# Hashed attention of a fused four-layer kernel: score rounds of eight heads in four PSUM banks, two fixed banks for the hash logits

## The chip, the cores and the metric

The kernel runs on one core of a Trainium2 chip. The metric is the device time of one execution in microseconds (us). The kernel before takes 2997.41 us, the median of three runs from 2996.24 to 2998.95. About 0.2% (6 us) is what a measurement of this kernel can tell from no change.

## The reference

Four transformer layers follow each other, each an attention and a feed-forward part with residual and layer norm. Input is 4096 tokens of 128 features (16 sequences of 256), all in float32. The change touches only the fourth attention, cut here to what matters:

```
Q, K, V = heads(Wq), heads(Wk), heads(Wv)             # 16 heads of 8 features
projK   = K @ planes_T                                # 8 tables of 4 bits per head
logitsK = tanh(projK) / scale @ protos_T              # 8 tables x 16 corners
probsK  = softmax(logitsK, axis=corner)               # = 128 buckets per head
bucket_K = probsK^T @ K;  bucket_V = probsK^T @ V
attn = softmax(Q @ bucket_K^T / sqrt(8))              # over 128 buckets
out  = (attn @ bucket_V) @ Wo^T + bo
```

## The kernel before

`build` runs eight phases one after the other; the fourth attention is phase 6, `lsh_attention` (L1219). It works on 16 sequences; two make a group of 512 tokens, which is the unit of loads, residual, norm and stores. PSUM is one tensor `bank` of 8 banks of 512 float32 columns.

The order of work is written out by hand: each of the five engines runs over the same list of sections (n, step), n from -4 to 20 and step 0 to 3, and at each does its share for several sequences at once (a software pipeline). In section n of the kernel before:

- for sequence n+4, step 1: `hashes` (projK in transposed form, then a tanh on ScalarE), and `keys_values` for its group at step 2;
- for sequence n+3, one *unit* a step (one unit is 128 tokens x 8 heads x 128 buckets): `logits` on TensorE, `corner_max` on VectorE, `turn_cmax` (a transpose), `cmax_copy` on ScalarE, `lower_logits` (TensorE subtracts the maximum), `corner_exps` on ScalarE, `corner_sums` on VectorE, `weigh_corners` on GpSimd. `logits` of a unit is at a step's end, the rest in the next step;
- for sequence n+2: `sum_buckets` (steps 1, 2), `sums_copy`, `turn_sums` and `buckets_out` (step 3);
- for sequence n+1: `turn_keys`, `keys_copy`, `key_heads` (step 0);
- for sequence n: `query_scores`, four heads a step, and their `maxima` on VectorE; `shifts` at step 3;
- for sequence n-1: `turn_shift` (step 1), `key_scores`, four heads a step (steps 1, 2, 3 and the next 0), and their `exps` on ScalarE;
- for sequence n-2: `weigh` (step 3), the sum over values;
- for sequence n-3: `weighed_out`, `turn_o` (step 1), `attended`, `turn_att`, `att_copy` (step 3);
- for group g at section 2g+5: `output` and `residual` (step 1), `norm` (step 2), `turn` and `store` at step 0 of the next.

Banks 0 to 5 are three slots of two banks (L1247 to L1280). Every use of a slot (a pair of query heads, a pair of key heads, a unit, hash, kv, project, output, turn) takes the next slot in turn, and `vacated` (L1421) makes TensorE wait for the reader of the use three entries earlier. A pair of heads takes 256 of the 512 columns of each of its two banks. Bank 6 holds sums over buckets or values. Bank 7 (`MISC`) holds all small transposes in one fixed order (`misc`), each waiting for the reader of the one before.

The order on TensorE within a step is: `query_scores`, `sum_buckets`, `turn_cmax`, `lower_logits`, `weigh`, `turn_sums`, hash, kv, project, `output`, `turn`, `turn_keys`, `turn_shift`, `key_scores`, `logits`, `turn_o`, `turn_att`.

Of the kernel before, what the change touches and what calls it, by code (L numbers as in the profile page):

```python
# [5 lines left out]
ALU = mybir.AluOpType  # L6
# [7 lines left out]
P = 128  # L14
SEQ = 256
# [1203 lines left out]
def lsh_attention(core, name, wq, wk, wkv, wo, bo, planes, protos, temp):  # L1219
# [7 lines left out]
    heads_of = lambda pair: QUADS[pair // 2][2 * (pair % 2):2 * (pair % 2) + 2]  # L1227
    row_of = lambda h: 32 * (h // 4)
    O_BANK, MISC = 6, 7
    SCALE = float(DH) ** -0.5  # L1230
    UNITS, PROBS, VALUES, KEYS = 5, 6, 5, 3
    out_section = lambda g: 2 * g + 5
# [3 lines left out]
    output_at = {(out_section(g), 1): g for g in range(groups)}  # L1236
    turn_at = {(out_section(g) + 1, 0): g for g in range(groups)}
# [5 lines left out]
    def keys_at(n, step):  # L1243
        seq, quad = (n - 2, 3) if step == 0 else (n - 1, step - 1)
        return (seq, quad) if is_seq(seq) else None

    slots, misc = [], []  # L1247
    for n, step in sections:
        unit_before = unit_at(n, step - 1) if step else unit_at(n - 1, 3)
        if is_seq(n):  # L1250
            slots += [("q", n, 2 * step), ("q", n, 2 * step + 1)]
        if unit_before is not None:
            misc.append(("unit", unit_before))
        if step == 3 and is_seq(n + 2):
            misc.append(("sums", n + 2))
        if hash_at(n, step) is not None:
            slots.append(("hash", hash_at(n, step), 0))
        if kv_at(n, step) is not None:
            slots.append(("kv", kv_at(n, step), 0))
        if project_at(n, step) is not None:  # L1260
            slots.append(("project", project_at(n, step), 0))
        if (n, step) in output_at:
            slots.append(("output", output_at[n, step], 0))
        if (n, step) in turn_at:
            slots.append(("turn", turn_at[n, step], 0))
        if step == 0 and is_seq(n + 1):
            misc.append(("keys", n + 1))
        if step == 1 and is_seq(n - 1):
            misc.append(("shift", n - 1))
        if keys_at(n, step):  # L1270
            seq, quad = keys_at(n, step)
            slots += [("k", seq, 2 * quad), ("k", seq, 2 * quad + 1)]
        if unit_at(n, step) is not None:
            slots.append(("unit", unit_at(n, step), 0))
        if step == 1 and is_seq(n - 3):
            misc.append(("o", n - 3))
        if step == 3 and is_seq(n - 3):
            misc.append(("att", n - 3))
    slot_of = {entry: n % 3 for n, entry in enumerate(slots)}
    slot_before = {entry: slots[n - 3] for n, entry in enumerate(slots) if n >= 3}  # L1280
    misc_before = {entry: misc[n - 1] for n, entry in enumerate(misc) if n}

    with ExitStack() as ctx:
# [42 lines left out]
        prob = sb("prob", [P, PROBS, 4, SEQ])  # L1326
# [10 lines left out]
        first_bank = lambda entry: 2 * slot_of[entry]  # L1337
        MASKS = 3

        with nc.Block() as block:  # L1340
# [23 lines left out]
            def _(pool):  # L1364
# [16 lines left out]
                def key_heads(n):  # L1381
                    pool.wait_ge(keys_out, n + 1)
                    if n >= KEYS:
                        pool.wait_ge(k_made, 8 * (n - KEYS + 1))
# [17 lines left out]
                for n, step in sections:  # L1402
                    if (n, step) in output_at:
                        norm_root(output_at[n, step])
                    unit = unit_at(n, step - 1) if step else unit_at(n - 1, 3)
                    if unit is not None:
                        weigh_corners(unit)
                    if step == 0 and is_seq(n + 1):
                        key_heads(n + 1)
# [4 lines left out]
            def _(pe):  # L1414
# [6 lines left out]
                def vacated(entry):  # L1421
                    if entry not in slot_before:
                        return
                    kind, n, part = slot_before[entry]
                    if kind == "q":
                        pe.wait_ge(maxed, 8 * n + part + 1)
                    elif kind == "k":
                        pe.wait_ge(expd, 8 * n + part + 1)
                    elif kind == "unit":
                        pe.wait_ge(corner_exp, n + 1)  # L1430
                    elif kind == "hash":
                        pe.wait_ge(hash_out, 2 * n + 2)
                    elif kind == "kv":
                        pe.wait_ge(kv_out_a, n + 1)
                        pe.wait_ge(kv_out_v, n + 1)
# [14 lines left out]
                def hashes(n):  # L1450
                    g, s = n // 2, n % 2
                    b = first_bank(("hash", n, 0))
                    pe.wait_ge(xg_in[g % 2], 16 * (g // 2 + 1))
                    vacated(("hash", n, 0))
                    for c in range(4):
                        last = pe.matmul(bank[:, b + c // 2, c % 2 * SEQ:(c % 2 + 1) * SEQ], wkp[:, c * P:(c + 1) * P],
# [5 lines left out]
                def keys_values(g):  # L1462
                    b = first_bank(("kv", g, 0))
                    vacated(("kv", g, 0))
                    for t in range(TILES):
                        last = pe.matmul(bank[:, b + t // 2, (t % 2) * SEQ:(t % 2 + 1) * SEQ],
# [4 lines left out]
                def project(g):  # L1471
                    vacated(("project", g, 0))
                    pe.matmul(bank[:, first_bank(("project", g, 0)), :], wqs[:], core.xg[:, g % 2, 8:], start=True,
                              stop=True).then_inc(projected, 1)

                def logits(unit):
                    seq, t, half = unit // 4, unit % 4 // 2, unit % 2
                    b = first_bank(("unit", unit, 0))
                    vacated(("unit", unit, 0))
                    if unit % 4 == 0:  # L1480
                        pe.wait_ge(hash_out, 2 * seq + 2)
                    for c in range(4):
                        for k in range(2):
                            e = 2 * half + k
                            last = pe.matmul(bank[:, b + k, c * P:(c + 1) * P],  # L1485
# [10 lines left out]
                def lower_logits(unit):  # L1496
                    b = first_bank(("unit", unit, 0))
                    pe.wait_ge(cmax_out, unit + 1)
                    for k in range(2):
                        last = pe.matmul(bank[:, b + k, :], cmax_t[32 * k:32 * k + 32, unit % 2, :],  # L1500
# [4 lines left out]
                def sum_buckets(seq, t):  # L1505
# [3 lines left out]
                    if t == 0:  # L1509
# [3 lines left out]
                        if seq >= 5:  # L1513
                            pe.wait_ge(o_out, seq - 4)
# [22 lines left out]
                def query_scores(n, quad):  # L1537
                    g, s = n // 2, n % 2
                    if quad == 0:
                        pe.wait_ge(q_out, g + 1)  # L1540
                        pe.wait_ge(kz_made, n + 1)
                    pairs = [("q", n, 2 * quad), ("q", n, 2 * quad + 1)]
                    places = [(h, first_bank(entry) + e) for entry in pairs for e, h in enumerate(heads_of(entry[2]))]
                    for entry in pairs:
                        vacated(entry)
                    for t in range(2):
                        for i, (h, b) in enumerate(places):
                            row = row_of(h)
                            last = pe.matmul(bank[:, b, t * P:(t + 1) * P],
# [1211 lines left out]
```

## Time and profile before

| | us |
|---|---|
| median of three runs | 2997.41 |
| the profiled execution | 3005.65 |
| its span | 3003.9 |
| phase 6 in it (2069 to 2677) | 608 |
| first to last query scores (2156.7 to 2640.3) | 484 |
| eleven full sections, n = 2 to 12 (2214.95 to 2593.78) | 378.8 |

Times of the trace are read from the span's start. The other seven phases are the same in both kernels. "Granted clock" is the share of 2.4 GHz that the throttle let TensorE have: 1.00 is 2.4 GHz and 0.50 is 1.2 GHz. A duration printed for a group of matmuls runs to the modelled end of the last one; the next group starts somewhat earlier, so that a cost on TensorE is best read from start to start.

### The profile page before, as it was taken

To read this page: it belongs to the slowest core of one execution; us is meant where nothing else is said; L and a number is where in the kernel's file an instruction comes from. 1 tells how busy PE (TensorE), PEld (TensorE's weight loads), DVE (VectorE), ACT (ScalarE), POOL (GpSimd) and SP (SyncE) were. 2 spreads that over 40 slices of the span, in tenths; PEclk is the share of its full clock that TensorE was granted. 3 is DMA by queue.
4 is the path that set the end of the run, shared out by engine and by line. 5 is a ranking of instruction groups with operands and counts; after the bars stand their busy time and mean duration, and the time that the engine had idled before them with its cause. 6 is when DMAs were issued, how large, how long until landed. Compare 5 with 4: busy or idle time off the path is not lost. (4 is left out here: it accounts for less than half of the span.)

```text
span 3003.9 us, 53047 instructions
## 1 busy us (share of the span) xinstructions
PE 2335.6 (78%) x21008; PEld 1801.7 (60%) x21008; DVE 1454.2 (48%) x3504; ACT 884.9 (29%) x1488; POOL 524.3 (17%) x763
## 2 busy tenths in 40 slices
PE   4887887999959989798896666076778877868887
PEld 2665556878746666587785544044555655547676
DVE  3555544444444444356654544833565566542333
ACT  0333332332213333323331111022233333344443
POOL 1343430000021121000000000611333233200000
PEclk8999997999979999799997666588687788779999
DMA  3000000000010000100001010321000000010000
GB/s 111 5 23 23 19 19 29 29 15 28 21 67 5 30 23 20 39 15 29 22 20 66 29 42 23 117 84 56 4 8 5 15 19 12 19 39 11 21 21 18
DMA packets 48406, 90.26 MB, mean 30 GB/s; under 512 B 6848, under 2 KB 12491, under 8 KB 47182
## 3 DMA queue, kind: packets, MB, share of 16 engines
q1 hardware_dynamic: 27854, 55.97, 5.3%
q10 hardware_dynamic: 20352, 31.46, 2.9%
q8 instruction: 144, 2.36, 0.3%
q14 instruction: 56, 0.46, 0.0%
HBM read 22.41 MB, written 2.10 MB: 8 GB/s over the span
## 5 line engine op out<-in xcount | busy, mean ns | idle before, releaser
L1131 DVE TENSOR_REDUCE a_smax<-bank 128x2 f32<-128x320 f32 (+2 forms) x512 | 232.6, 518 | 240.1 <-PE bank L867 240.1
L352 PE MATMUL bank<-wide,m_hid 128*128 128x128 f32 x2048 | 284.6, 284 | 54.2 <-DVE m_hid L485 54.0
L352 PEld LDWEIGHTS bank<-wide,m_hid 128*128 128x128 f32 x2048 | 274.3, 198 | 83.4 <-DVE m_hid L485 65.3
L485 DVE TENSOR_TENSOR m_hid<-m_silu,bank 128x512 f32<-128x512 f32 x256 | 176.0, 688 | 290.3 <-PE bank L344 247.8
L402 ACT ACTIVATE m_silu<-bank 128x512 f32<-128x512 f32 x256 | 153.2, 598 | 496.1 <-PE bank L344 496.0
L1021 ACT ACTIVATE a_prob<-bank 128x768 f32<-128x768 f32 (+1 forms) x256 | 179.9, 755 | 380.8 <-PE bank L902 380.7
L174 POOL TENSOR_TENSOR var_eps<-meanvar,eps 128x4 f32<-128x4 f32 x40 | 8.0, 199 | 1353.4 <-DVE meanvar L154 1353.4
L342 PE MATMUL bank<-m_x_hi,m_w_hi 128*128 128x512 f32 x512 | 230.7, 451 | 1.6 <-DVE m_x_lo L426 1.6
L343 PE MATMUL bank<-m_x_lo,m_w_hi 128*128 128x512 f32 x512 | 210.0, 410 | 0.0
L344 PE MATMUL bank<-m_x_hi,m_w_lo 128*128 128x512 f32 x512 | 208.5, 407 | 0.0
L896 PE MATMUL bank<-a_qf,a_kz 32*128 32x160 f32 (+2 forms) x2048 | 134.7, 353 | 63.9 <-DVE a_smax L1131 62.1
L1378 POOL TENSOR_TENSOR a_corner<-a_corner,a_csum 128x1024 f32<-128x1024 f32 x64 | 123.6, 1931 | 328.3 <-DVE a_csum L1832 328.3
L896 PEld LDWEIGHTS bank<-a_qf,a_kz 32*128 32x128 f32 x2048 | 88.6, 194 | 94.2 <-issue 85.4
L849 PE MATMUL bank<-a_masks,identb 128*128 128x160 bf16 x1024 | 105.7, 237 | 39.0 <-DVE a_smax L1131 30.3
L1830 DVE TENSOR_REDUCE a_csum<-a_corner 128x64 f32<-128x1024 f32 x64 | 78.1, 1220 | 109.3 <-ACT a_corner L1687 109.3
L867 PE MATMUL bank<-a_kz,a_qf 32*128 32x160 f32 (+2 forms) x2048 | 118.9, 348 | 0.0
L1823 DVE TENSOR_REDUCE a_cmax<-bank 128x64 f32<-128x1024 f32 x64 | 78.0, 1218 | 79.2 <-PE bank L1485 79.2
L344 PEld LDWEIGHTS bank<-m_x_hi,m_w_lo 128*128 128x128 f32 x512 | 101.6, 198 | 23.1
L849 PEld LDWEIGHTS bank<-a_masks,identb 128*128 128x128 bf16 x1024 | 71.6, 99 | 70.3 <-DVE a_smax L1131 43.6
L342 PEld LDWEIGHTS bank<-m_x_hi,m_w_hi 128*128 128x128 f32 x512 | 103.2, 202 | 15.4 <-DVE m_x_lo L426 1.7
L921 PE MATMUL bank<-a_prob,a_vpad 128*32 128x160 f32 (+2 forms) x2048 | 108.6, 332 | 2.5 <-POOL a_prob L761 2.2
L343 PEld LDWEIGHTS bank<-m_x_lo,m_w_hi 128*128 128x128 f32 x512 | 102.3, 200 | 12.9
(377 smaller groups left out, 4697.3 us busy)
## 6 DMA issues: line engine op xcount, KB each, us to landing
xg<-x_feat SPq DMA_DIRECT2D x64, 256.0 KB, 2.3
xr<-x_tok SPq DMA_DIRECT2D x64, 256.0 KB, 2.3
x_tok<-xn ACTq DMA_DIRECT2D x56, 256.0 KB, 2.4
x_feat<-xnf ACTq DMA_DIRECT2D x56, 256.0 KB, 2.4
wide<-in_m_w SPq DMA_DIRECT2D x6, 1024.0 KB, 6.9
f_wst<-in_f_up SPq DMA_DIRECT2D x9, 512.0 KB, 4.0
f_wst<-in_f_down SPq DMA_DIRECT2D x9, 512.0 KB, 4.9
wide<-in_f_h SPq DMA_DIRECT2D x2, 1024.0 KB, 8.4
```

Of the source, the lines that this page charges most:

```text
L342: pe.matmul(to, hi, x_hi[:, u], start=True, stop=False)
L343: pe.matmul(to, hi, x_lo[:, u], start=False, stop=False)
L344: return pe.matmul(to, lo, x_hi[:, u], start=False, stop=True)
L352: last = pe.matmul(bank[:, DOWN + e % 2, t * P:(t + 1) * P], hid[:, f % 2, t * P:(t + 1) * P], w2[:, f, :], start=(f % FT == 0 and t == 0) ...
L402: act.activation(silu[:, f % 2, :], bank[:, UP1 + f % 2, :], ACT.Silu).then_inc(silu_done, 1)
L485: dve.tensor_tensor(hid[:, f % 2, :], silu[:, f % 2, :], bank[:, UP3 + f % 2, :], ALU.mult).then_inc(hid_done, 1)
L849: pe.matmul(bank[:, b, c + m0:c + m0 + mask.shape[1]], core.identb[:], mask, start=(r == 0), stop=False, skip_group_check=True)
L867: last = pe.matmul(bank[:, b, c:c + width], qf[row:row + 32, g % 2, s * SEQ + tile * P:s * SEQ + (tile + 1) * P], kz[row:row + 32, g % 2, ...
L896: pe.matmul(bank[:, b, c:c + width], kz[row:row + 32, g % 2, h % 4, s * SEQ + tile * P:s * SEQ + (tile + 1) * P], qf[row:row + 32, g % 2, ...
L1021: act.activation(prob[:, pair % 4, :, 0:nk], bank[:, b:b + 2, 0:nk], ACT.Exp).then_inc(expd, 1)
L1131: last = dve.tensor_reduce(smax[:, s, qt, h:h + 5:4], bank[:, b:b + 2, c:c + keys], AX_X, ALU.max)
L1378: pool.tensor_tensor(tile, tile, csum[:, unit % 2].unsqueeze(2).to_broadcast([P, 64, 16]), ALU.mult).then_inc(weighted, 1)
```

## The change

`ROUNDS` replaces the pairs. Query and key scores now come in two rounds of eight heads per sequence: queries at steps 0 and 2, keys of sequence n-1 at steps 1 and 3, each round in banks 0 to 3, bank r for the two heads of row group r, so that a bank's 512 columns are full. The number of matmuls and their shapes stay. `exps` reads two whole banks (128x1024) instead of two half ones (128x512): 64 instructions instead of 128. `maxima` reads one whole bank instead of two halves, as many as before. Units have banks 4 and 5 for themselves, so `logits` waits for `corner_exps` of the unit before; hash, kv, project, output and turn use banks 0 and 1 between the rounds. The tail of a sequence (`weigh`, `turn_o`, `attended`, `turn_att`, and the group's output and turn) comes up to one section earlier. The order on each engine is rewritten.

```diff
+    ROUNDS = tuple(tuple((r, e, QUADS[2 * part + e][r]) for e in range(2) for r in range(4)) for part in range(2))
+    U_BANK, O_BANK, MISC = 4, 6, 7
-    UNITS, PROBS, VALUES, KEYS = 5, 6, 5, 3
+    UNITS, PROBS, VALUES, KEYS = 5, 3, 5, 3        # prob tiles now hold eight heads
-    hash_at = lambda n, step: n + 4 if step == 1 and is_seq(n + 4) else None
-    kv_at = lambda n, step: group_at(n + 4) if step == 2 else None
-    project_at = lambda n, step: group_at(n + 2) if step == 3 else None
+    output_at = {(2 * g + 4, 1): g for g in range(groups)}
+    turn_at = {(2 * g + 4, 3): g for g in range(groups)}
+    hash_at = lambda n, step: n + 4 if step == 2 and is_seq(n + 4) else None
+    kv_at = lambda n, step: group_at(n + 4) if step == 0 else None
+    project_at = lambda n, step: group_at(n + 1) if step == 0 else None
+    query_at = lambda n, step: (n, step // 2) if step % 2 == 0 and is_seq(n) else None
+    keys_at = lambda n, step: (n - 1, step // 2) if step % 2 and is_seq(n - 1) else None
...
                 def logits(unit):
-                    vacated(("unit", unit, 0))
+                    if unit:
+                        pe.wait_ge(corner_exp, unit)
...
                 def query_scores(n, part):
+                    for b in range(4):
+                        vacated(("q", n, part), b)
                     for t in range(2):
+                        for r, e, h in ROUNDS[part]:
+                            row = 32 * r
+                            last = pe.matmul(bank[:, r, e * SEQ + t * P:e * SEQ + (t + 1) * P],
...
TensorE, order within a step:
+                        query_scores(*query_at(n, step))
+                        key_scores(*keys_at(n, step))
+                        turn_cmax(unit_last(n, step))
+                        lower_logits(unit_last(n, step))
+                        keys_values(kv_at(n, step))
+                        project(project_at(n, step))
+                        output(output_at[n, step])
+                        hashes(hash_at(n, step))
+                        turn(turn_at[n, step])
+                        turn_keys(n + 1)            # step 0
+                        weigh(n - 2)                # step 0
+                        turn_shift(n - 1)           # step 0
+                        turn_o(n - 2)               # step 1
+                        sum_buckets(n + 2, step - 1)  # steps 1, 2
+                        turn_sums(n + 2)            # step 3
+                        turn_att(n - 2)             # step 3
+                        logits(unit_at(n, step))
...
ScalarE:
+                        weighed_out(n - 2)          # step 1
+                        cmax_copy(unit_last(n, step))
+                        exps(*keys_at(n, step), 0)
+                        corner_exps(unit_last(n, step))
+                        exps(*keys_at(n, step), 1)
+                    (values_copy, query_out, hash_tanh, store, keys_copy, shift_copy)
+                        sums_copy(n + 2)            # step 2
+                        att_copy(n - 2)             # step 3
...
VectorE:
+                        corner_max(unit_last(n, step))
+                            maxima(*query_at(n, step), b)   # b = 0 to 3
+                        shifts(n)                   # step 2
+                        attended(n - 2)             # step 2
+                        corner_sums(unit_last(n, step))
+                        values_copy(kv_at(n, step))
+                        buckets_out(n + 2)          # step 3
+                        residual(output_at[n, step])
+                        norm(output_at[n, step - 1])
```

The entries of `MISC` in step 3 are now the unit's maximum, then the sums of sequence n+2, then the attention of n-2, one directly behind the other on TensorE. On GpSimd `norm_root` moves behind `weigh_corners` and `key_heads` of its step.

## Rows read from the trace of the kernel before

**Rows 1.** The windows: per stretch, busy us of each engine, granted clock, DMA share, GB/s.
```profile
2069.00:2156.00 87.00, 60.17 (x404) 40.51 (x406) 38.56 (x55) 23.49 (x39) 22.17 (x17) 0.62 0.06 22
2215.00:2594.00 379.00, 306.25 (x3469) 213.40 (x3472) 220.06 (x331) 143.98 (x264) 123.12 (x102) 0.80 0.04 12
2423.00:2449.00 26.00, 19.43 (x263) 14.18 (x260) 15.90 (x22) 12.14 (x24) 9.35 (x8) 1.00 0.06 22
2411.00:2421.00 10.00, 6.74 (x63) 3.36 (x59) 7.14 (x10) 1.87 (x4) 3.16 (x2) 0.55 0.01 2
```
**Rows 2.** The waits, 2214 to 2594: total, times, longest.
```profile
PE bank L1494 <- DVE a_cmax L1823: 16.3, 22, 2.6
...
PE bank L1571 <- ACT a_corner L1687: 12.7, 13, 1.1
```
**Rows 3.** Timeline, TensorE, section 8: start, us, group of instructions, idle before it.
```profile
2434.54 1.97 PE L1456 MATMUL bank<-xg,a_wkp 128*128 128x256 f32 x8 [1.21 <-ACT a_corner L1687]
...
2436.88 0.71 PE L1571 MATMUL bank<-a_qf,a_kz 32*128 32x256 f32 x8
...
2437.69 1.05 PE L1485 MATMUL bank<-a_protos_bd,a_hashed 32*128 32x128 f32 x16
2438.67 0.66 PE L1604 MATMUL bank<-ident,a_ot 128*128 128x128 f32 x4
2439.26 0.73 PE L1549 MATMUL bank<-a_kz,a_qf 32*128 32x128 f32 x16
2439.91 1.07 PE L1520 MATMUL bank<-a_corner,a_kv 128*16 128x128 f32 x32
2440.91 0.30 PE L1494 MATMUL bank<-ident,a_cmax 128*64 128x128 f32 x1
2441.56 0.50 PE L1500 MATMUL bank<-a_lower,a_cmax_t 32*128 32x512 f32 x2 [0.35 <-ACT a_cmax_t L1680]
```
**Rows 4.** Timeline, ScalarE and VectorE on one unit, section 7, and one pair of maxima.
```profile
2381.43 1.28 DVE L1848 TENSOR_REDUCE a_smax<-bank 128x4 f32<-128x512 f32 x2
...
2382.76 1.02 ACT L1687 ACTIVATE a_corner<-bank 128x1024 f32<-128x1024 f32 x1 [0.60 <-PE bank L1500]
2383.82 1.22 DVE L1830 TENSOR_REDUCE a_csum<-a_corner 128x64 f32<-128x1024 f32 x1 [1.10 <-ACT a_corner L1687]
...
2385.07 0.55 DVE L1832 RECIPROCAL a_csum<-a_csum 128x64 f32<-128x64 f32 x1
...
2387.91 1.23 DVE L1823 TENSOR_REDUCE a_cmax<-bank 128x64 f32<-128x1024 f32 x1 [1.95 <-PE bank L1485]
```
**Rows 5.** Timeline, VectorE: one residual (first and last), one norm, one bucket copy.
```profile
2403.06 0.69 DVE L1870 TENSOR_TENSOR acc<-bank,xr 128x512 f32<-128x512 f32 x1 [2.83 <-PE bank L1620]
...
2404.70 0.38 DVE L1877 BATCH_NORM_AGGREGATE meanvar<-stats 128x2 f32<-128x6 f32 x4
...
2411.35 2.69 DVE L1886 TENSOR_SCALAR xn<-acc,meanvar,rstd 128x128 f32<-128x128 f32 x4
...
2421.66 0.28 DVE L1842 COPY a_vpad<-bank 128x128 f32<-128x128 f32 x1
```
**Rows 6.** Timeline, TensorE: the stall behind that norm, weigh after it, weigh elsewhere.
```profile
2415.23 0.42 PE L1494 MATMUL bank<-ident,a_cmax 128*64 128x128 f32 x1 [2.54 <-DVE a_cmax L1823]
...
2416.72 3.64 PE L1593 MATMUL bank<-a_prob,a_vpad 128*32 128x256 f32 x32
...
2609.87 1.93 PE L1593 MATMUL bank<-a_prob,a_vpad 128*32 128x256 f32 x32
```
**Rows 7.** Timeline of the start of the phase: the same reduction in two steps.
```profile
2100.51 1.16 DVE L1823 TENSOR_REDUCE a_cmax<-bank 128x64 f32<-128x1024 f32 x1
...
2106.10 1.16 DVE L1823 TENSOR_REDUCE a_cmax<-bank 128x64 f32<-128x1024 f32 x1
```
**Rows 8.** Timeline of the end: the last sequence's turn and the last store.
```profile
2663.02 1.06 PE L1604 MATMUL bank<-ident,a_ot 128*128 128x128 f32 x4
...
2674.73 0.54 ACTq L1719 DMA_DIRECT2D x_feat<-xnf  x1
```

More of the change, by code:

```diff
@@ L1248, in lsh_attention @@
+    query_at = lambda n, step: (n, step // 2) if step % 2 == 0 and is_seq(n) else None
+    keys_at = lambda n, step: (n - 1, step // 2) if step % 2 and is_seq(n - 1) else None
+    entries, misc = [], []
     for n, step in sections:
[L1249 to L1253, printed above, removed]
+        if query_at(n, step):
+            entries.append((("q",) + query_at(n, step), range(4)))
+        if keys_at(n, step):
+            entries.append((("k",) + keys_at(n, step), range(4)))
+        if unit_last(n, step) is not None:
+            misc.append(("unit", unit_last(n, step)))
+        if kv_at(n, step) is not None:
+            entries.append((("kv", kv_at(n, step), 0), range(2)))
+        if project_at(n, step) is not None:
+            entries.append((("project", project_at(n, step), 0), range(1)))
+        if (n, step) in output_at:
+            entries.append((("output", output_at[n, step], 0), range(1)))
+        if hash_at(n, step) is not None:
+            entries.append((("hash", hash_at(n, step), 0), range(2)))
+        if (n, step) in turn_at:
+            entries.append((("turn", turn_at[n, step], 0), range(1)))
+        if step == 0 and is_seq(n + 1):
+            misc.append(("keys", n + 1))
+        if step == 0 and is_seq(n - 1):
+            misc.append(("shift", n - 1))
+        if step == 1 and is_seq(n - 2):
+            misc.append(("o", n - 2))
@@ L1266, in lsh_attention @@
[L1266 to L1278, printed above, removed]
@@ L1279, in lsh_attention @@
-    slot_of = {entry: n % 3 for n, entry in enumerate(slots)}
-    slot_before = {entry: slots[n - 3] for n, entry in enumerate(slots) if n >= 3}
+        if step == 3 and is_seq(n - 2):
+            misc.append(("att", n - 2))
+    before, holder = {}, {}
+    for entry, banks in entries:
+        for b in banks:
+            before[entry, b] = holder.get(b)
+            holder[b] = entry
     misc_before = {entry: misc[n - 1] for n, entry in enumerate(misc) if n}
@@ L1402, in _ @@
                 for n, step in sections:
+                    if unit_last(n, step) is not None:
+                        weigh_corners(unit_last(n, step))
+                    if step == 0 and is_seq(n + 1):
+                        key_heads(n + 1)
                     if (n, step) in output_at:
                         norm_root(output_at[n, step])
[L1405 to L1409, printed above, removed]
                     if (n + 1, step) in output_at:
@@ L1574, in key_scores @@
                         pe.wait_ge(shift_out, n + 1)
-                    for i, (h, b) in enumerate(places):
-                        row = row_of(h)
-                        last = pe.matmul(bank[:, b, 0:SEQ], spread[row:row + 32, h % 4, :], shift[row:row + 32, s, :],
+                    for r, e, h in ROUNDS[part]:
+                        row = 32 * r
+                        last = pe.matmul(bank[:, r, e * SEQ:(e + 1) * SEQ], spread[row:row + 32, h % 4, :], shift[row:row + 32, s, :],
                                          start=False, stop=True, skip_group_check=True)
-                        if i % 2:
+                        if e and r % 2:
@@ L1906, in _ @@
                         norm(output_at[n, step - 1])
-                    if unit_at(n, step) is not None:
-                        corner_max(unit_at(n, step))
-                    if step == 3 and is_seq(n):
-                        shifts(n)
 def ternary_ffn(core, name, w, out=None):
```

259 lines of the change are left out of this document (99 added, 160 removed).

## The prediction

> **What bounds the kernel now.** I read the windows first, then the waits, then the timeline. Seven phases are untouched, so only phase 6 counts (608 us of the span). The eleven full sections, n = 2 to 12, take 379 us, 34.4 us each, with TensorE busy 306 us (27.8 a section) against 220, 144 and 123 for VectorE, ScalarE and GpSimd [rows 1]. So TensorE sets the pace, idle for the other 6.6 us a section, and at a mean granted clock of 0.80; in one 26 us stretch it had 1.00. The waits name its two idle places: it waits for `corner_max` and, in front of the next user of a slot, for `corner_exps` [rows 2]. The timeline shows why. The third slot in turn was last a unit's, so key scores, hash or kv stand 1.2 us until the unit's exponential is done [rows 3].
>
> **TensorE's work, which stays.** All matmuls remain. At full clock, from start to start [rows 3]: logits 1.0 to 1.1, say 1.1; four query heads 0.65, so a round 1.3; four key heads with their shift 0.8, so a round 1.5 to 1.6; `turn_cmax` to `lower_logits` 0.65, of which 0.35 idle; lower 0.43 (its printed 0.50 less the overlap); a set of four 128-column matmuls 0.6 (`turn_o`; taken too for `turn_shift`, `turn_sums`, turn; output 0.9, being two passes); hash 1.8 to 1.9; kv the same; project half, 0.95; `sum_buckets` 1.0; `weigh` 1.9 [rows 6]; the small transposes 0.2 to 0.4. One section: 4 x (1.1 + 0.3 + 0.43) + 2.6 + 3.0 + 1.9 + 0.5 + 0.2 + 2.0 + 1.8 + 0.55 + 0.6 + 0.4 = 20.9, and every other section kv, project, output and turn, 4.2: on average 23.0. The trace has 27.8 busy. The 4.8 between are the price of the half clock (with a few tenths of modelled ends).
>
> **The change, step by step at full clock.** I follow each new step from the start of the logits that end the step before. Other prices [rows 4]: `corner_max` 1.23, corner exponential 1.02, sums with reciprocal 1.77, one bank of maxima 0.64 (a pair 1.28; half banks or whole, 512 columns either way). The new `exps` of 128x1024 does not occur; the corner exponential has its shape and function, so 1.02, with 1.2 (two of the old 0.6) as upper end and 0.9 as lower. Residual 2.0, norm 2.7, both bucket copies 0.5 [rows 5].
>
> Step 0: logits 1.1, query round to 2.4; `corner_max` is done at 2.4, so the 0.2 to 0.6 of waiting in front of `turn_cmax` go. Lower ends at 3.5 and the corner exponential at 4.7, beneath kv or project: the 1.2 us wait goes too. Odd sections: project 0.95, keys 0.2, weigh 1.9, shift 0.5: 7.1. Even: kv instead: 8.1.
> Step 1: key round to 2.6, lower to 3.7. ScalarE does half of `exps` first (3.2 to 4.2), then the corner exponential, to 5.2. Odd: `turn_o` and `sum_buckets` reach 5.3. Even: output in bank 0 waits for that half to 4.3: 6.8. The added exponential lies beside TensorE's own work; without it, it would cost up to 1.0.
> Step 2: VectorE ends step 1's sums at 7.05 and, in even sections, the residual at 9.1, so `corner_max` starts late. Odd: lower ends at 4.1, hash and `sum_buckets` to 6.9. Even: 7.5.
> Step 3, odd: key round, lower to 3.7, `turn_sums` to 4.2. Then **a new wait**. `turn_att` needs bank 7, which is free only after `buckets_out`, and that stands on VectorE behind `corner_sums`, behind the corner exponential, behind half of `exps`: 3.2 + 1.0 + 1.0 + 1.8 + 0.5 = 7.6. TensorE idles 3.4 us, with the next logits queued behind; `corner_max`, and all of the next step, wait for those. Step 3 is 8.0. In the kernel before, key scores and logits stood between the two. Even: the norm, now last in step 2 on VectorE, ends 4.0 into step 3, so `corner_max` ends at 5.2, lower at 6.35, exponentials at 7.9, bucket copies at 10.2: 10.7.
> The wait's bounds: 0, if the copies came before the sums, and 3.4 as worked out; nothing in the order allows less, so I take 3.4.
>
> Sums: odd 7.1 + 5.3 + 6.9 + 8.0 = 27.3; even 8.1 + 6.8 + 7.5 + 10.7 = 33.1; mean 30.2, of which 7.2 idle. So the idle time is not less than the 6.6 of now. It is gathered in one place instead of being spread in pieces of 0.35 to 1.2 over every step.
>
> **The clock** decides the sign. After a 2.5 us stall the granted clock over 10 us is 0.55, and `weigh`, 1.5 us later, takes 3.64 instead of 1.93 [rows 1, 6]: one long stall costs about 2.9 us (1.7 on weigh, 1.2 on the work around it). The stretch at 1.00 holds 19.4 us busy in 26 [rows 1]; new steps 0 and 1, and step 2 in odd sections, are idle for less than a sixth. So I charge one such loss a section: 30.2 + 2.9 = 33.1, 1.3 less than now. Ends for this charge: 1.0 (the clock low only while TensorE stands anyway) and 4.8 (as now).
>
> Edits at nothing: `exps` in 64 instead of 128 instructions saves at most 0.1 us a round on ScalarE, which is busy 38%; kv and hash copies, `store`, and GpSimd's `norm_root` behind `weigh_corners` (1.9 us at most) lie beside TensorE's work. `prob` in three buffers of eight heads waits for a weigh of the section before. SP's loads are released by `projected` and `kv_done`; group g's project comes half a section or so later, with over 60 us until the data is needed. The stores move up with the tail on ScalarE's queue, and nobody waits for them but the end.
>
> **The start.** With units alone, a step is now VectorE's round of 5.6 us [rows 7] at a mean clock of 0.62 [rows 1]. New logits wait for the corner exponential: 1.16 + 0.42 + 0.35 + 0.85 + 1.05 at half clock is 3.8, and logits at half clock 2.1: 5.9. Twelve steps lose 0.3 each, 3.6. Kv now stands ahead of the first hash in the same banks: 1.9. Sum +5.5. Sections 0 and 1 have no `turn_att`; 0.
>
> **The end.** From section 13 (2593.8) to the last store (2675.3) is 81.5 us [rows 8]. New: with no units, rounds alternate in the same banks: query 1.3, four maxima 2.6, keys 1.5, two exponentials 2.1, hand-overs 0.15, so 7.65 for half a sequence. Section 13 17.3 (its first step has a unit), 14 15.3, half of 15 7.65, 2 for half clock: 42.3. Then from the start of the last query round: with its maxima 3.95; keys and two exponentials 3.65 (7.6); weigh of sequence 14 and the shift 2.45 (10.05); the last two key rounds, the first waiting 0.5 for the shift's copy, with their exponentials to 16.6; group 6's turn, held by its norm, and `turn_att` to 17.8; the last weigh with its copy to 20.3, up to 22 at half clock, say 21.2; and from `turn_o` to the store the 12.3 of now [rows 8]: 33.5. Sum 75.8, so 6 less: the output one section earlier removes little but the wait of the last `turn_o` for group 6.
>
> **Sum:** -1.3 x 11 = -14.3, +5.5, -6: about -15. The profiled execution (3005.65) would come to 2990.5; the median is 8.2 below it, so 2982.
>
> **A rule of the Trainium skill** speaks against the change: Perfetto Trace Analysis, section Optimizing Tensor Performance, has independent matmul groups rotate through different PSUM banks so that reading one overlaps the next group's matmuls; here the three-slot rotation goes and all rounds share four banks. Rival D is that rule.
>
> **Rivals.**
> B, slower: the clock stays as it is now, since the stall in step 3 (3.4 us, and two of 2.5 in even sections) brings it down each time. Place: from `turn_att` on. Price 4.8 instead of 2.9: 35.0 a section, +0.6 x 11 - 0.5 = +6; if step 0 (7.6 us of work) and step 3 run wholly at half, another 1 each section, +17: 3003 to 3014. It decides from 4.2 us a section on, where the gain is gone. For it: 0.80 with idle pieces no longer than 2.6. Against: the stretch at 1.00 with as much idle.
> C, much faster: the charge is 1.0: 31.2, -3.2 x 11 - 0.5 = -36: 2962.
> D, slower: the evacuation of a round is not covered in full sections either: two round trips of 7.65 and the other 17.4 of TensorE in a row make 32.7, with 2.9 for the clock 35.6: +1.2 x 11 - 0.5 = +13: 3010. Against: between rounds stand 3 us or more of other TensorE work.
> E, no change: the charge is 3.7 to 4.7 us; gathering the idle time gains nothing. The banks are split as said, but the waits only move: 2992 to 3003.
>
> **How the numbers follow.** Forecast (2970 to 2991) 0.42, C 0.13: faster 0.55. E: within 0.2% (6 us, about what a measurement of this kernel can tell from no change) 0.14. B 0.23, D 0.08: slower 0.31. The range reaches over half of C and B: 2957 to 3010.
>
> **What would show it.** The wait of TensorE for the corner exponential ahead of scores and hash (12.7 us and its like) gone; a wait of `turn_att` for the bucket copy (L1842's counterpart) of about 3 us, 11 times; a section of 33 us, alternating short and long; `exps` at 1.0 us; the granted clock of the full sections 0.85 to 0.90. Wrong it would be if the clock were below 0.80, if `turn_att` did not wait, or if key rounds waited for maxima in full sections.

## The result, and the profile after

| | before | after |
|---|---|---|
| median of four runs, us (before: the three of above and one more) | 2996.82 | 3033.41 |
| lowest to highest, us | 2983.82 to 2998.95 | 3026.87 to 3038.31 |
| profiled execution, us (span) | 3005.65 (3003.9) | 3038.31 (3036.6) |
| first setup matmul of phase 6 to the first query scores | 80.0 | 88.9 |
| sections 0 and 1 | 58.2 | 59.9 |
| eleven full sections, n = 2 to 12 (one) | 378.8 (34.4) | 410.7 (37.3) |
| section 13 to the last store | 81.5 | 85.3 |

The ratio of after to before is 1.0123, interval 1.0091 to 1.0156. The forecast was 2982, the range ended at 3010, so the prediction was wrong in sign and the result lies outside its range. Phase 6 took 46.3 us more (8.9 + 1.7 + 31.9 + 3.8); the seven untouched phases were 13.5 us shorter in this execution (9.2 ahead of phase 6, 4.4 behind it), and the spans differ by 32.7. The program ahead of phase 6 is the same in all kernels here, and from one execution to the next it took 2055 to 2077 us.

The windows of after, one row for the full sections and one for the start (columns as in [rows 1]):

```profile
2216.34:2627.07 410.73, 310.68 (x3480) 220.67 (x3480) 223.19 (x349) 136.44 (x222) 124.60 (x104) 0.75 0.04 13
...
2067.00:2156.40 89.40, 64.67 (x410) 42.07 (x412) 37.04 (x45) 21.99 (x36) 21.64 (x14) 0.63 0.02 6
```

Against [rows 1] the busy time of TensorE is nearly the same, 310.7 for 306.2, at 0.75 of the clock for 0.80. Idle it is 100.0 us, 9.1 a section, for 6.6. Where it waits is in the waits of after in the same stretch (total, times, longest), against [rows 2]:

```profile
PE bank L1486 <- DVE a_att L1843: 46.8, 11, 4.5
PE bank L1599 <- DVE a_vpad L1822: 27.6, 11, 3.2
PE bank L1491 <- ACT a_cmax_t L1664: 15.3, 44, 0.3
PE bank L1486 <- DVE a_cmax L1803: 5.5, 22, 0.7
PE bank L1606 <- ACT a_prob L1719: 2.6, 5, 0.5
```

The waits for the unit's exponential are gone, as meant. In the kernel before they were four rows with 35.2 us in all, the 12.7 of [rows 2] and these:

```profile
PE bank L1456 <- ACT a_corner L1687: 12.1, 10, 1.2
PE bank L1466 <- ACT a_corner L1687: 5.6, 5, 1.1
PE bank L1629 <- ACT a_corner L1687: 4.8, 4, 1.2
```

Two new waits stand in their place, once a section each, the two first rows of after, with 74.4 us in all. The second was priced in the prediction. The first, the larger, is in no step of it. Its timeline in after, section 6, step 2, VectorE and TensorE together:

```profile
2384.25 1.19 DVE L1803 TENSOR_REDUCE a_cmax<-bank 128x64 f32<-128x1024 f32 x1
...
2385.36 2.47 DVE L1828 TENSOR_REDUCE a_smax<-bank 128x4 f32<-128x512 f32 x4
...
2387.96 0.35 DVE L1842 RECIPROCAL a_den<-bank 128x32 f32<-128x32 f32 x1
...
2388.34 0.42 DVE L1843 TENSOR_TENSOR a_att<-bank,a_den 128x256 f32<-128x256 f32 x1
...
2388.91 0.39 PE L1486 MATMUL bank<-ident,a_cmax 128*64 128x128 f32 x1 [4.50 <-DVE a_att L1843]
```

The unit's maximum was ready at 2385.4. But `turn_cmax` (L1486) writes into bank 7, whose last user was `turn_o` of step 1, and bank 7 is free only when `attended` (L1842, L1843) has read it. The changed VectorE order puts `attended` behind the four maxima of the query round and the shifts. So TensorE, with lower, hash, bucket sums and logits queued behind, stands until 2388.9.

The next stretch shows what follows. First the priced wait, in step 3 of the same section, on VectorE and TensorE:

```profile
2399.61 1.22 DVE L1810 TENSOR_REDUCE a_csum<-a_corner 128x64 f32<-128x1024 f32 x1 [2.52 <-ACT a_corner L1670]
...
2401.48 0.28 DVE L1822 COPY a_vpad<-bank 128x128 f32<-128x128 f32 x1
...
2401.90 0.66 PE L1599 MATMUL bank<-ident,a_att 128*128 128x128 f32 x2 [2.02 <-DVE a_vpad L1822]
...
2409.92 3.64 PE L1580 MATMUL bank<-a_prob,a_vpad 128*32 128x256 f32 x32
```

and the windows of after over the same 40 us, in four pieces:

```profile
2384.00:2394.00 10.00, 5.15 (x38) 3.39 (x34) 7.12 (x16) 2.12 (x4) 2.25 (x4) 0.66 0.00 0
2394.00:2404.00 10.00, 6.88 (x99) 5.45 (x92) 5.20 (x8) 4.79 (x8) 3.30 (x2) 0.80 0.15 54
2404.00:2414.00 10.00, 9.65 (x80) 5.02 (x76) 5.48 (x7) 2.04 (x4) 3.25 (x4) 0.52 0.14 52
2414.00:2424.00 10.00, 6.86 (x130) 5.53 (x128) 6.06 (x8) 3.86 (x6) 3.99 (x4) 0.99 0.01 2
```

Behind the second stall, TensorE is busy 9.65 us of 10 at a granted clock of 0.52, the 1.2 GHz level, and `weigh` takes 3.64 us where it takes 1.93 at full clock [rows 6]. The piece after that has 0.99. This is so in about every second section: of the eleven uses of `weigh` in the full sections of after, five take 3.64 us and four 1.93 or 1.94, and the two between stand at the ends.

### The profile page after: what moved, and what is told of

Read it like the earlier page. It is cut to its first block and busy times, and to the rows that moved or that the text cites. A ratio compares the mean times of both kernels' runs of the same rounds, so it can differ in the third digit from the quotient of the medians.

```text
span 3036.6 us, 52925 instructions
## 1 busy us (share of the span) xinstructions
PE 2337.3 (77%) x21008; PEld 1806.3 (59%) x21008; DVE 1451.5 (48%) x3504; ACT 875.3 (29%) x1424; POOL 525.7 (17%) x763
## 5 line engine op out<-in xcount | busy, mean ns | idle before, releaser
L342 PEld LDWEIGHTS bank<-m_x_hi,m_w_hi 128*128 128x128 f32 x512 | 102.9, 201 | 15.3 <-DVE m_x_lo L426 1.7
```

The costliest lines, as they stand in the source:

```text
L342: pe.matmul(to, hi, x_hi[:, u], start=True, stop=False)
```

## The experiments

All but the last are edits of the kernel after or, where said, of the kernel before; the diffs are shortened. The ratio is to the kernel before on the same chip, as recorded, which isn't exactly the quotient of the two medians (for e2 that would be 1.0022); a section is the mean of n = 2 to 12 in the profiled execution.

| kernel | median us | ratio and interval | section us | clock there |
|---|---|---|---|---|
| before | 2992.08 (beside e1 to e4), 2996.05 (e5 to e8), 2994.09 (e9 to e11) | 1 | 34.4 | 0.80 |
| e1_att | 2991.12 | 0.9988 (0.9965 to 1.0011) | 33.6 | 0.80 |
| e2_bucket | 2998.54 | 1.0004 (0.9978 to 1.0030) | 34.3 | 0.80 |
| e3_both | 2960.46 | 0.9879 (0.9851 to 0.9907) | 31.1 | 0.83 |
| e4_filler | 2993.82 | 1.0003 (0.9974 to 1.0033) | 34.2 | 0.88 |
| e5_att_filler | 2952.60 | 0.9868 (0.9833 to 0.9904) | 30.1 | 0.95 |
| e6_norm | 2944.69 | 0.9831 (0.9794 to 0.9869) | 29.4 | 0.86 |
| e7_corner | 2965.99 | 0.9915 (0.9882 to 0.9948) | 31.0 | 0.84 |
| e8_both_filler | 2938.63 | 0.9819 (0.9783 to 0.9855) | 29.5 | 0.92 |
| e9_norm_filler | 2942.06 | 0.9833 (0.9776 to 0.9891) | 29.3 | 0.92 |
| e10_before_filler | 2996.25 | 1.0017 (0.9984 to 1.0051) | 35.1 | 0.80 |
| e11_after_again | 3032.59 | 1.0150 (1.0089 to 1.0211) | 37.3 | 0.75 |

### e1, e2 and e3: the two waits, one by one and together

e1_att moves `attended` to the head of step 2 on VectorE:

```diff
                 for n, step in sections:
+                    if step == 2 and is_seq(n - 2):
+                        attended(n - 2)
...                  (corner_max, maxima, shifts)
-                    if step == 2 and is_seq(n - 2):
-                        attended(n - 2)
```

e2_bucket moves the bucket copies of step 3 in front of the unit's sums:

```diff
+                    if step == 3 and is_seq(n + 2):
+                        buckets_out(n + 2)
...                  (corner_sums, values_copy)
-                    if step == 3 and is_seq(n + 2):
-                        buckets_out(n + 2)
```

e3_both has both edits.

> The changed kernel with one edit: on VectorE, attended(n-2) of step 2 comes first in the step instead of behind corner_max, four maxima and shifts. Theory W (the waits on bank 7 are the loss): in the changed kernel turn_cmax idles 46.8 us for the attention's read of bank 7 in 11 sections. With attended first it waits only for corner_max, so a section falls from 37.3 by about 3 us (2.5 of maxima and 0.2 of shifts leave the chain, and some clock): the kernel is 30 to 45 us faster than the changed one, about 2990 to 3003. Rival S (a slow clock is the loss, the wait only its cover): the idle time moves to the next wait, under 12 us gained, 3020 or more. Rival V (VectorE's order is the bound): attended ahead of corner_max makes corner_max later by 0.8 in each such step, which eats a quarter of the gain: 10 to 25 us gained.

> The changed kernel with one edit: on VectorE, buckets_out of step 3 comes ahead of corner_sums instead of behind. Theory W: turn_att, which idles 28.3 us for the bucket copy, waits no more (lower ends, turn_sums, copies 0.5: about 1 us later at most), so 2 to 2.5 us a section: 22 to 35 us faster than the changed kernel, 2998 to 3011. Rival S: under 10 us gained, since the next wait takes its place (logits for corner_exps at most 1 us later). Both agree on the row: the wait of turn_att for the bucket copy goes under 10 us.

> The changed kernel with both edits (attended first in step 2, buckets_out ahead of corner_sums in step 3). Theory W: the two gains add, 55 to 75 us under the changed kernel, 2958 to 2978 and so 20 to 38 us below the kernel before; a full section 31.5 to 32.5 us, granted clock of the full sections above 0.80. Rival S: the sum is less than two thirds of the two single gains, 2985 or more, and the clock stays at 0.75.

Measured, the windows of e1, e2 and e3 over the full sections, in this order:

```profile
2212.12:2582.17 370.05, 298.60 (x3480) 214.40 (x3480) 222.77 (x349) 136.35 (x222) 124.51 (x104) 0.80 0.04 15
```
```profile
2215.83:2592.91 377.08, 296.91 (x3483) 214.99 (x3480) 223.95 (x347) 135.59 (x222) 122.56 (x103) 0.80 0.04 14
```
```profile
2216.23:2557.84 341.61, 287.57 (x3474) 206.52 (x3474) 222.17 (x347) 135.69 (x222) 122.56 (x103) 0.83 0.05 16
```

e1 takes 3.7 us from a section and e2 3.1; e3, with both, takes 6.3. The two gains add to within 0.5 us, so each wait cost its own part and neither hid behind the other. The section of e3 is shorter than the 31.5 to 32.5 expected. In e1 the wait for `a_att` is gone and `turn_cmax` waits for its own maximum instead:

```profile
PE bank L1486 <- DVE a_cmax L1803: 23.6, 33, 1.8
```

and in e2 `turn_att` waits 0.7 at most:

```profile
PE bank L1599 <- DVE a_vpad L1822: 7.4, 11, 0.7
```

The step left out of the prediction (e1's) thus costs about 1.4% of the kernel, from 1.0123 to 0.9988, a little more than the 1.2% by which the change was slower. The wait that the prediction did price costs 1.2% (1.0004 in e2). Undoing either one brings the kernel level with before, and neither alone makes it faster. With both gone it is 1.2% faster than the kernel before; which part of the change (packing, unit banks, tail, order) gives this, no run tells.

The windows also say how the gains are made up. Per section, with idle the section less the busy time, and the filler that is explained below taken out of the busy time (its sum is from the trace):

| | section | idle | filler | TensorE's own work | clock |
|---|---|---|---|---|---|
| before | 34.4 | 6.6 | | 27.8 | 0.80 |
| after | 37.3 | 9.1 | | 28.2 | 0.75 |
| e1 | 33.6 | 6.5 | | 27.1 | 0.80 |
| e2 | 34.3 | 7.3 | | 27.0 | 0.80 |
| e3 | 31.1 | 4.9 | | 26.1 | 0.83 |
| e4 | 34.2 | 7.8 | 2.1 | 24.3 | 0.88 |
| e5 | 30.1 | 5.4 | 2.3 | 22.4 | 0.95 |
| e6 | 29.4 | 4.2 | | 25.2 | 0.86 |

The own work is the same matmuls in all of them, so its differences are the clock. Of e1's 3.7 us, 2.6 are idle time and 1.1 the clock; of e2's 3.1 us, 1.8 and 1.3.

### e4 and e5: is it the stall, or the clock behind it?

e4_filler leaves every wait of after and puts matmuls that nobody reads into bank 6, just in front of the waiting `turn_att`:

```diff
+                    if step == 3 and is_seq(n - 2) and is_seq(n + 3):
+                        for i in range(8):
+                            pe.matmul(bank[:, O_BANK, 0:P], core.ident[:], core.ident[:], start=True, stop=True)
                     turn_att
```

e5_att_filler is e1 with this filler.

> The changed kernel with eight matmuls (128x128x128 float32) of no use into bank 6 in front of turn_att in step 3 of sections 2 to 12; they stand in the stall of 2 to 3.2 us and change no output. They take 1.2 us at full clock and 2.4 at half, beneath the stall. Theory C (the stall brings the clock down and this costs up to 2.9 us in the next step): the clock of the full sections rises from 0.75 to 0.80 or more and the kernel is 10 to 25 us faster than the changed one. Rival N (the granted clock does not depend on this stall): clock 0.75 and the same time within 6 us, or up to 8 us slower where the filler outlasts the stall.

> The changed kernel with attended first in step 2 and the eight filler matmuls in front of turn_att in step 3; the wait for the bucket copy stays. It stands beside the kernel with both waits gone (section 31.1 us, clock 0.83). Theory C (what the stall in step 3 costs is the clock behind it, and the stall's own time little): time within 10 us of the kernel with both edits, so 0.3% either way of a ratio of 0.988, a section 30.5 to 31.5 us, clock 0.90 or more. Rival W (the stall's own 2 to 3 us a section count in full): slower than the kernel with both edits by 15 to 30 us, a section of 32.5 us or more.

Timeline of e4, TensorE in step 3 of section 7, and then its row of waits for the bucket copy:

```profile
2414.63 1.95 PE L1649 MATMUL bank<-ident 128*128 128x128 f32 x16
...
2417.80 0.41 PE L1599 MATMUL bank<-ident,a_att 128*128 128x128 f32 x2 [1.23 <-DVE a_vpad L1825]
```
```profile
PE bank L1599 <- DVE a_vpad L1825: 8.5, 10, 1.4
```

The eight float32 matmuls show as sixteen passes of 2 us in all, where 1.2 was expected. `turn_att` doesn't come earlier by them: in after and in e4 alike it starts 4.1 us after the start of `lower_logits` in nearly every full section. Yet the windows of e4 and e5 are

```profile
2213.19:2588.96 375.77, 290.07 (x3656) 216.04 (x3656) 221.02 (x349) 136.28 (x222) 124.48 (x104) 0.88 0.04 15
```
```profile
2200.05:2530.70 330.65, 270.88 (x3651) 207.46 (x3651) 219.78 (x349) 136.45 (x222) 124.70 (x104) 0.95 0.05 17
```

e4 takes 3.2 us from each section, as much as e2, which removed the wait itself, and more than was expected (36 us by the ratio, where 10 to 25 were). TensorE is busy 20.6 us less than in after (290.1 for 310.7) although it does 23.0 us of useless work. So the granted clock is worth microseconds here: the stretch between `lower_logits` and `turn_att` is as long as before, and all of the gain comes from the other work running faster, 24.3 for 28.2 us a section.

That is not to say that the wait cost nothing by its length. e2, which took the wait away, won 1.8 us of idle time and only 1.3 by the clock; and the filler raised the clock further (0.88) than taking the wait away did (0.80). The filler is activity of its own, so it buys more than what this one stall had cost. e5 shows the same: it keeps this stretch and fills it, and its section is still 1.0 us shorter than that of e3, which removes both waits (clock 0.95 for 0.83; the kernels, 0.9868 and 0.9879, can't be told apart). So a charge for the clock exists, but it is no fixed price per long stall; its size is taken up below.

### e6 and e7: one more step of the same kind

The wait left in e3 was for `corner_max`, late in even sections behind the norm. Timeline of e3, VectorE and TensorE:

```profile
2424.19 2.69 DVE L1866 TENSOR_SCALAR xn<-acc,meanvar,rstd 128x128 f32<-128x128 f32 x4
...
2428.07 0.30 PE L1486 MATMUL bank<-ident,a_cmax 128*64 128x128 f32 x1 [1.79 <-DVE a_cmax L1803]
```

e6_norm is e3 with the norm one step later, right behind `corner_max`, and the group's `turn` behind `turn_sums`:

```diff
                     corner_max(unit_last(n, step))
+                    if (n, step - 2) in output_at:
+                        norm(output_at[n, step - 2])
...
-                    if (n, step - 1) in output_at:
-                        norm(output_at[n, step - 1])
```

e7_corner is e6 with `corner_exps` ahead of both halves of `exps` on ScalarE, and `output` behind `sum_buckets` on TensorE:

```diff
+                    corner_exps(unit_last(n, step))
                     exps(*keys_at(n, step), 0)
-                    corner_exps(unit_last(n, step))
                     exps(*keys_at(n, step), 1)
```

> Both edits, and a third: norm of a group directly behind corner_max in step 3 (VectorE) instead of at the end of step 2, and the turn of that group behind turn_sums on TensorE. In even sections the norm (2.7 us) delayed corner_max of step 3, and turn_cmax waited 1.8 us for it. Theory W: 1.5 to 2 us in every other section, and some clock: 8 to 15 us below the kernel with both edits (ratio to before 0.983 to 0.986). Rival M (the wait moves to turn, which now stands for the norm): under 4 us.

> The kernel with the norm moved, and corner_exps ahead of both halves of exps on ScalarE, output behind sum_buckets on TensorE. It tells what the exponential of the scores in front of the unit's costs: theory L (VectorE's late corner_sums of step 1 delays corner_max of step 2 by 1.0 us a section, and output waited 0.5 for the half): 0.7 to 1.2 us a section, 8 to 14 us faster than with the norm alone. Rival H (hidden beside TensorE's own work, as the prediction had it): within 5 us; or slower, where the second half of exps holds back the next query round.

Windows of e6, then of e7:

```profile
2218.67:2541.69 323.02, 276.77 (x3483) 200.24 (x3480) 214.64 (x347) 135.53 (x222) 122.57 (x103) 0.86 0.04 16
```
```profile
2213.60:2554.51 340.91, 288.59 (x3473) 206.75 (x3475) 215.92 (x345) 138.02 (x221) 123.32 (x104) 0.84 0.04 15
```

e6 gains 1.7 us a section on e3, 0.7 of it idle time and 1.0 the clock, and 0.9831 is at the edge of what was expected of it (0.983 to 0.986). e7 was expected to be another 8 to 14 us faster; it gives the gain back, 1.6 us a section. Its waits have two rows that e6's have not or have smaller:

```profile
PE bank L1614 <- ACT a_prob L1719: 7.7, 5, 1.5
PE bank L1538 <- ACT a_prob L1719: 4.5, 9, 0.9
```

The group's turn and the query scores use banks that `exps` has to read, and `exps` is now an exponential later. These rows are 12.2 us of waiting; in all TensorE is idle 6.1 us longer than in e6 and busy 11.8 us longer, at 0.84 of the clock for 0.86. The order of the change on ScalarE (one half, corner, other half) together with `output` ahead of the bucket sums is thus better than this one; the two edits of e7 weren't run apart.

### e8, e9, e10 and e11: filler elsewhere, and after again

e8_both_filler is e3 with the filler of e4, e9_norm_filler e6 with it, e10_before_filler the kernel before with eight such matmuls in step 3 ahead of `turn_cmax` (behind a wait on `sums_out` that is long fulfilled), and e11_after_again is the kernel after, unchanged.

> Both edits and the eight filler matmuls in front of turn_att, where the wait is only 0.7 us now, so that they add 1.2 us of work at full clock to each of 11 sections. Theory C (clock): the granted clock of the full sections rises from 0.83 to 0.90 or more and gives back 2 us a section or more, so the time is equal to or up to 15 us below the kernel with both edits. Rival N: the clock rises less than that and the added work shows: 8 to 20 us slower than with both edits.

> Both edits, the norm moved, and the eight filler matmuls in front of turn_att. Theory C (clock): with the norm moved the full section was 29.4 us at a clock of 0.86; the filler alone took 1.6 us off the section of the kernel with both edits. If the two add, the section is 28 to 28.7 us, the clock 0.93 or more and the ratio to before 0.973 to 0.979. Rival N: the filler's own 1.2 us a section is no longer covered, and the time is that of the kernel with the norm moved (0.981 to 0.985) or above.

> The kernel before, unchanged but for eight filler matmuls into bank 6 in step 3 of sections 2 to 12, ahead of turn_cmax, where every other section stalls 2.5 us for a late corner_max. It tells whether the price of the half clock lay in the kernel before as well: theory C: the clock of its full sections rises from 0.80 to 0.85 or more and it is 8 to 25 us faster than before, although it does more. Rival N (only the new, longer stalls cost clock): same or up to 12 us slower, clock 0.82 or less.

> The changed kernel as it is, on the chip of this call, to set the ratios of the other runs against it: 1.012 by its first timing, 1.009 to 1.016 if the chips agree.

Windows of e8, e9, e10 and e11 in this order:

```profile
2205.15:2529.33 324.18, 276.73 (x3659) 210.24 (x3660) 221.11 (x347) 136.37 (x222) 124.19 (x104) 0.92 0.05 17
```
```profile
2213.55:2535.38 321.83, 277.61 (x3659) 209.94 (x3659) 213.82 (x347) 136.42 (x222) 124.10 (x104) 0.92 0.05 17
```
```profile
2199.88:2586.39 386.51, 329.75 (x3645) 245.05 (x3641) 217.84 (x331) 144.19 (x263) 122.54 (x102) 0.80 0.03 12
```
```profile
2204.65:2615.38 410.73, 310.62 (x3480) 220.65 (x3480) 223.24 (x349) 136.44 (x222) 124.69 (x104) 0.75 0.04 13
```

In e8 the filler raises the clock from 0.83 to 0.92 and takes 1.6 us from a section, though the waits of `turn_att` that it stands in were only 0.7 us long. In e9 it raises it from 0.86 to 0.92, and what the clock gives the filler takes: TensorE is busy 277.6 for 276.8, and the total is e6's, as the rival of that run had it. The intervals of e6, e8 and e9 overlap, so the three are one result, 1.7 to 1.8% faster than before; without useless work e6 is the version to keep.

In e10 the clock of before doesn't rise at all (0.80), TensorE is busy 23.7 us longer, and the section is 0.7 longer; the total can't be told from no change. The wait for `corner_max`, 16.3 us in [rows 2], fell to 4.1 in e10, so the filler did lie in that stall, and `weigh` behind it takes 1.93 or 1.94 us in every full section, where in before most took 3.44 to 3.64. But this loss wasn't saved, it moved: four of the eleven fillers themselves run at about half speed (3.1 to 3.8 us for 2.05), and TensorE's own work is only 0.4 us a section shorter. No idle piece in the full sections of e10 is longer than 1.2 us, and the clock is still 0.80. So long stalls are not needed for a low clock. The longest pieces left are the waits of 1.1 to 1.2 us for the unit's exponential, which the filler doesn't touch, these two rows above all:

```profile
PE bank L1571 <- ACT a_corner L1691: 12.3, 13, 1.1
PE bank L1456 <- ACT a_corner L1691: 12.1, 10, 1.2
```

That it is these which hold the clock down in the kernel before is my reading; no run took them away alone. e11 repeats the sections of after to 0.01 us (410.73 again).

## Why the prediction was wrong, step by step

**Step 2 of the section, the step that failed.** It was priced 6.9 and 7.5 us as if `turn_cmax` and the lower matmuls followed `corner_max` at once. The prediction followed the order of bank 7 for `turn_att` in step 3, but not for `turn_cmax` in step 2, though its predecessor `turn_o` has its reader, `attended`, behind 2.5 us of maxima in the VectorE order of the diff. Measured: a wait of 46.8 us, 11 times, and 3.7 us a section when undone (e1). The prediction's own prices would have given it: behind `corner_max` come four maxima (2.56), the shifts (0.1) and `attended` (0.8), so `turn_cmax` comes 3.5 us later and the section is 36.6 instead of 33.1, an estimate; measured 37.3. That alone turns the forecast from 15 us faster to some 24 slower.

**Step 3, the new wait: right, but wrong in size.** 3.4 us in each section were forecast; it came 11 times with 27.6 us in all, 2.5 each, at most 3.2.

**The clock charge: wrong in size and in its rule.** Taken as 2.9 us a section, with ends 1.0 and 4.8. Measured: busy 28.2 less the 23.0 of full clock, 5.2, beyond the upper end. (The 23.0 is itself at least 0.6 too high: in e5, at 0.95 of the clock, TensorE's own work is 22.4. Each charge here is that much larger.) The prediction's rule was one long stall, one loss of 2.9, and nothing for short idle pieces. The runs don't bear it out. In the kernel before, with a charge of 4.8, only three idle pieces of the full sections are longer than 2 us (2.5 to 2.6). Taking either long stall away gave back 1.1 or 1.3 us of clock, both together 2.1; and e3, with no wait above 1.8 us left, still pays 26.1 less 23.0, 3.1 us a section. So the larger part of the 5.2 stays when the long stalls are gone, and the prediction had put that part at nothing. Which idle pieces it goes with stays open; e10 points to the short ones. The predicted mark "wrong if the clock is below 0.80" came true, with 0.75.

**The sum of a section.** Forecast 33.1 = 23.0 + 7.2 idle + 2.9; measured 37.3 = 23.0 + 9.1 + 5.2. Of the 4.2 between, 1.9 are idle time and 2.3 the clock; over eleven sections this is +31.9 where -14.3 was forecast, three quarters of the 61 us by which phase 6 was missed. Sections 0 and 1, put at nothing, took 1.7. The section was to alternate by 5.8 us, 27.3 and 33.1 before the clock; from section 4 to 11 it was about 37 and 38. e1 shows that the rest of the working was near: without the wait of step 2 the same sections alternate between 31.3 and 36.9, by 5.6, and the mean of all eleven is 33.6. That this mean is within 0.5 of the forecast is partly luck, since idle time is 0.7 below what was worked out and the clock charge 1.2 above.

**The start.** +5.5 forecast, +8.9 measured. The wait of logits for the unit's exponential is there in after, and that of kv for the copy ahead of it:

```profile
2077.15 1.97 PE L1448 MATMUL bank<-xg,a_wkp 128*128 128x256 f32 x8 [0.83 <-ACT a_kv L1685]
...
2084.85 2.08 PE L1477 MATMUL bank<-a_protos_bd,a_hashed 32*128 32x128 f32 x16 [1.12 <-ACT a_corner L1670]
```

The term for kv ahead of the first hash held: the first `corner_max` starts 13.5 us behind the first matmul of the phase for 11.4 before, +2.1 where 1.9 was taken. The loss per step did not. From the first to the eleventh `corner_max` it is 70.8 us for 63.8, so 0.7 a step where 0.3 was taken, and logits wait for the exponential only three times, 2.8 us in all. The clock is the same as before, 0.62 and 0.63, and no run took the start apart. What makes the other steps longer stays open.

**The end.** -6 forecast, +3.8 measured, the largest single miss behind the sections: 9.8 us. Sections 13 and 14 took 20.9 and 17.8 us where 17.3 and 15.3 were worked out at full clock and 2 us allowed for the half clock. The key rounds do wait for the maxima of the round before in the same banks, as worked out:

```profile
2660.11 2.09 PE L1559 MATMUL bank<-a_qf,a_kz 32*128 32x256 f32 x16 [2.65 <-DVE a_smax L1828]
```

The clock of this end is 0.74, where it was 0.83 before, and the 2 us for it were too little. For section 13 a run settles it. Here are its windows in after and in e4, which has no filler in this section:

```profile
2627.07:2647.90 20.83, 17.04 (x238) 11.32 (x237) 9.32 (x16) 7.58 (x12) 5.50 (x6) 0.80 0.01 2
```
```profile
2588.96:2606.60 17.64, 13.40 (x240) 9.46 (x237) 9.14 (x16) 7.59 (x12) 5.49 (x6) 1.00 0.01 2
```

At full clock the section takes 17.6 us, near the 17.3 worked out; at 0.80 it takes 3.2 more. Section 14 is 17.8 us or more in every edit of after (15.3 forecast), with a clock of 0.80 to 0.86, and no run has it at full clock.

**Rivals.** B is the nearest: the clock stays low, and its price, 4.8, was passed with 5.2. Its place was the stall of step 3, but taking that stall away (e2) gave back only 1.3 us by the clock. And even B gave 3003 to 3014, because the idle time of step 2 was in no case. So the result lay outside all the cases, not at the end of one. D, the rule of the Trainium skill (Perfetto Trace Analysis, section Optimizing Tensor Performance) that independent groups rotate through banks so that reading one overlaps the next, named an evacuation that isn't covered. In the full sections of after, key scores wait for no maxima at all (no such row among the waits), and only in the last sections do they, 6.9 us in three times. So where other TensorE work stands between two rounds the key rounds pay nothing for the shared banks, though output and turn wait 4.9 us there for half an `exps`; where none does, the trace agrees with the rule. The wait that decided was in bank 7, which all small transposes share one behind the other. They did so in the kernel before as well; what was new is where the reader of an entry stands in VectorE's order.

**What held.** The wait for the unit's exponential ahead of key scores, 12.7 us in [rows 2], and those like it ahead of hash, kv and turn are gone from the full sections. `exps` of 128x1024 takes 1.02 us, the four maxima 2.5, and the output waits 0.5 for half of `exps`, as its step in even sections had it.

## What to carry to other kernels

A buffer used in strict rotation ties the writer to the place of every earlier reader in that reader's own queue. When an order is rewritten, write down for every entry of every shared bank who reads the entry before it, and what stands ahead of this reader on its engine; here doing so for the entry that looked new, and not for its neighbour, was enough to miss the sign. When a forecast leaves idle time on the engine that sets the pace, price the clock too, and not by the long stalls alone: in e3, without them, the clock still cost 3.1 us of a section of 31.1. And test a reordering that comes out slower by moving one reader ahead before giving it up: two moved statements turned 1.2% slower into 1.2% faster, and a third, with the group's turn, into 1.7%.

## What the runs showed of the hardware

Useless matmuls in a stall of 2 to 3 us gave back 3.2 us of a 37 us section (e4): the granted clock over the full sections rose from 0.75 to 0.88 and busy time fell although there was more work. Taking the stall away instead (e2) gave 3.1 us with a clock of 0.80. Behind a pair of stalls of 4.5 and 2.0 us, TensorE ran 10 us at 0.52 while 96% busy. The same filler in the kernel before raised the clock not at all (e10): with no idle piece longer than 1.2 us, 57 us of idle time in 387, it stayed at 0.80, and the half-clock work moved from `weigh` to other matmuls. In e9 the filler raised the clock and gave nothing.
